# A second local attention whose first tile is projected and rotated among the last batches of the first gated stage

**Profile.** One profiled execution on the slowest core, in us unless ns is written; L12 is line 12 of the kernel. 1 busy time (PEld: TensorE's weight loads), 2 busy tenths in 40 slices (PEclk: granted clock), 3 DMA queues, 4 the chain that ended last, 5 costly groups with the idle time before them and its releaser, 6 DMA issues.

```text
span 538.3 us, 13813 instructions
## 1 busy us (share of the span) xinstructions
PE 496.2 (92%) x5324; PEld 355.8 (66%) x5324; DVE 445.5 (83%) x935; ACT 337.1 (63%) x775; POOL 254.5 (47%) x232
## 2 busy tenths in 40 slices
PE   7679999999984799999999999968999999999993
PEld 3346666666652377777777789925777777768993
DVE  6757778878777999999999867469999999995775
ACT  3445545455532488887888673357888888877452
POOL 4587697769334343342434333133433424332476
PEclk9999999999997899999999999989999999999998
DMA  5400000000000011121211202001111312111002
GB/s 169 133 0 2 2 2 1 3 1 1 2 1 1 20 43 30 36 46 25 46 29 43 47 10 80 1 7 35 42 35 34 89 26 46 30 41 29 6 4 75
DMA packets 21837, 17.19 MB, mean 32 GB/s; under 512 B 9698, under 2 KB 17292, under 8 KB 21772
## 3 DMA queue, kind: packets, MB, share of 16 engines
q1 hardware_dynamic: 21772, 16.31, 12.7%
HBM read 5.69 MB, written 1.05 MB: 13 GB/s over the span
## 4 chain that ended last, share of the span: by engine, by line
PE 51%; POOLq 18%; issue 14%; DVE 7%; POOL 6%; ACT 2%; DMA 0%; DVEq 0%; SPq 0%; ACTq 0%
POOLq L468 15%; PE wide L1444 10%; PE wide L1589 6%; PE bank L1554 5%; PE wide L1533 5%; PE wide L1503 4%; PE wide L1470 4%; PE bank L1444 4%; PE wide L1599 3%; PE bank L1544 2%; PE wide L1521 2%; PE bank L1521 2%; POOL rstd L463 2%; POOLq L462 2%; PE wide L1489 2%
## 5 line engine op out<-in xcount | busy, mean ns | idle before, releaser
L467 POOL TENSOR_TENSOR b_rn<-b_ss,power 128x16 f32<-128x16 f32 x32 | 94.2, 2944 | 157.5 <-DVE b_ss L1088 157.5
L467 POOL TENSOR_TENSOR a_rn<-a_ss,power 128x64 f32<-128x64 f32 x7 | 73.9, 10553 | 19.4 <-DVE a_ss L907 19.4
L1444 PE MATMUL wide<-b_wqkv,hT 128*128 128x512 f32 x128 | 70.8, 644 | 9.9 <-DVE b_ra L839 9.2
L737 ACT ACTIVATE b_p<-wide,b_mx 128x128 f32<-128x128 f32 x256 | 69.3, 389 | 5.7 <-DVE b_mx L1111 5.7
L633 ACT ACTIVATE a_exp<-wide,feat_bias 128x1024 f32<-128x1024 f32 x32 | 35.6, 1114 | 28.2 <-PE wide L1293 28.0
L1316 PE MATMUL wide<-a_f 64*128 64x128 f32 x768 | 51.5, 281 | 0.0
L1316 PEld LDWEIGHTS wide<-a_f 64*128 64x128 f32 x768 | 45.4, 188 | 6.3 <-issue 5.0
L1088 DVE TENSOR_REDUCE b_ss<-b_sq 128x16 f32<-128x1024 f32 x32 | 39.0, 1218 | 12.5 <-ACT b_sq L712 12.5
L1589 PE MATMUL wide<-c_hT,c_w 128*128 128x256 f32 x192 | 46.4, 380 | 0.0
L1533 PEld LDWEIGHTS wide<-b_vb,b_pT 128*64 128x64 f32 x512 | 32.4, 137 | 20.7 <-issue 16.8
L839 DVE TENSOR_TENSOR a_S<-wide,causal 128x1024 f32<-128x1024 f32 x32 | 39.1, 1222 | 8.0 <-PE wide L1316 7.6
(11 more groups left out here) (161 smaller groups left out, 1140.5 us busy)
## 6 DMA issues: line engine op xcount, KB each, us to landing
b_vb<-b_v SPq DMA_DIRECT2D x64, 130.0 KB, 2.4
b_wqkv<-L_ffn_wqkv SPq DMA_DIRECT2D x2, 768.0 KB, 5.2
result<-xn SPq DMA_DIRECT2D x8, 128.0 KB, 1.8
xs<-xs SPq DMA_DIRECT2D x32, 31.8 KB
c_w<-L_ffn_w SPq DMA_DIRECT2D x4, 170.5 KB
x<-L_attn_x SPq DMA_DIRECT2D x1, 512.0 KB, 6.2
b_wo<-L_ffn_wo SPq DMA_DIRECT2D x2, 256.0 KB, 5.9
x<-L_attn_x SPq DMA_DIRECT2D x2, 128.0 KB, 2.3
```

The costliest lines, as they stand in the source:

```text
L467: G.tensor_tensor(out, x, power[:, 0:1].broadcast_to(list(out.shape)), ALU.pow)
L737: last = nc.scalar.activation(b_p[:, h], wide[2][:, h * KEYS:(h + 1) * KEYS], ACT.Exp, bias=b_mx[:, h:h + 1], scale=-1.0)
L1444: return T.matmul(out, hT[:, i // UPS % 2, at:at + P], b_wqkv[:, a * INNER:(a + 1) * INNER], start=True, stop=True)
```

**Old kernel.**

- time, median of 3 runs: 539.77 us (539.69 to 541.01)
- the profiled execution: 540.05 us, span 538.3 us
- mean granted TensorE clock: 0.984
- busy over the span: PE, PEld, DVE, ACT, POOL: 92%, 66%, 83%, 63%, 47%
- 334 to 346 us (12 us of the first gated stage): busy PE, DVE, ACT: 12.00, 6.70, 4.52 us
- 350 to 354 us: busy PE, DVE, ACT: 2.11, 0.95, 2.43 us
- 354 to 358 us: busy PE, DVE, ACT; granted clock: 1.42, 3.90, 1.23 us; 0.89
- 358 to 362 us: busy PE, DVE, ACT; granted clock: 4.00, 3.06, 2.07 us; 0.68
- 380 to 390 us: busy PE, DVE, ACT; granted clock: 10.00, 9.74, 8.12 us; 1.00
- chain of waits, one full-clock gated batch: hidden, turns, hidden, output product: 1.30, 0.22, 1.30, 1.34 us of PE
- chain of waits, one 128-column turn (L1440), one pair of the full-clock projection (L1444): 0.11, 0.86 us of PE
- chain of waits, the last output product (L1599) ends, first turn of the attention begins: 349.9 us
- POOL, pow of one tile's norms (L467) and its minimum (L469): 2.92, 0.25 us

**Computes.**

```python
def _layer(x, wqkv, qs, ksc, wo, lg, lb, w1, b1, w2, b2):
    h = shift_token(x)
    q, k, v = jnp.split(h @ wqkv, 3, axis=-1)          # 128 -> 3 * 512, to 8 heads of 64
    q = l2norm(q) * qs
    k = l2norm(k) * ksc
    q, k = rotary_xpos(q, k)
    x = x + local_attention(q, k, v) @ wo
    h = layernorm(shift_token(x)) * lg + lb
    a, g = jnp.split(h @ w1 + b1, 2, axis=-1)          # 128 -> 2 * 341
    x = x + (a * gelu(g)) @ w2 + b2
    return x

x = x + layernorm(linear_attention(layernorm(x)))
x = x + layernorm(both_layers(layernorm(x)))
```

**Modification.**

- In layer 1 the opening of the attention is issued among layer 0's `c_step(3)` to `c_step(7)`. TensorE turns tile 0 behind `c_step(3)`, projects its queries and keys behind `c_step(4)`, and runs tile 1's turn, tile 1's queries and keys and tile 0's values ahead of `c_step(7)`; tile 0's rotated queries and keys are turned behind it. ScalarE and VectorE have their parts of tiles 0 and 1 between the same steps. `b_step(2)` follows.
- Tile 0 of layer 1 has PSUM homes apart from the gated stage's: its turned input and its queries in `bank[1]`, its keys in the upper half of `wide[2]`. Tile 1's turned input is in `bank[0]`.
- Every output product now has one home, `wide[2][:, 0:256]`, where odd batches had `wide[2][:, 768:1024]`; `c_out(m)` waits until product m-1 is added, where it waited for product m-2. This holds in both layers.
- The load of the exponential table stands ahead of `b_step(1)` on ScalarE, where it stood behind `b_step(0)`.

```diff
--- before.py
+++ after.py
@@ -334,8 +334,17 @@
         def normed_home(m):
             return (wide[1][:, 3 * SEQ:4 * SEQ], wide[2][:, 0:SEQ])[m % STEPS_C] if m % STEPS_C < 2 else bank[0][:, 0:SEQ]
 
-        def product_home(m):
-            return wide[2][:, 3 * SEQ:4 * SEQ] if m % 2 else wide[2][:, 0:SEQ]
+        product_home = wide[2][:, 0:SEQ]
+
+        def hT_home(l, i):
+            if l and i < 2:
+                return (bank[1], bank[0])[i][:, 0:P]
+            return wide[0][:, 0:P]
+
+        def qk_home(l, i, a):
+            if l and i == 0:
+                return wide[2][:, 512:1024] if a else bank[1][:]
+            return wide[1][:, a * INNER:(a + 1) * INNER]
 
         def halves_of(i):
 
@@ -697,20 +706,19 @@
                     b, u = i // UPS % 2, i % UPS
                     act.wait_ge(hT_ps, l * STEPS_B + i + 1)
                     at = u * P
-                    copy(hT[0:64, b, at:at + P], wide[0][0:64, 0:P]).then_inc(hT_sb, 1)
-                    copy(hT[64:P, b, at + 1:at + 1 + P], wide[0][64:P, 0:P]).then_inc(hT_sb, 1)
+                    copy(hT[0:64, b, at:at + P], hT_home(l, i)[0:64]).then_inc(hT_sb, 1)
+                    copy(hT[64:P, b, at + 1:at + 1 + P], hT_home(l, i)[64:P]).then_inc(hT_sb, 1)
 
                 def b_squares_q(i):
                     m = l * STEPS_B + i
                     act.wait_ge(q_ps, m + 1)
                     if m:
                         act.wait_ge(b_ss_ready, m)
-                    nc.scalar.activation(b_sq[:, 0:INNER], wide[1][:, 0:INNER], ACT.Square).then_inc(sqq_sb, 1)
+                    nc.scalar.activation(b_sq[:, 0:INNER], qk_home(l, i, 0), ACT.Square).then_inc(sqq_sb, 1)
 
                 def b_squares_k(i):
                     act.wait_ge(k_ps, l * STEPS_B + i + 1)
-                    nc.scalar.activation(b_sq[:, INNER:2 * INNER], wide[1][:, INNER:2 * INNER],
-                                         ACT.Square).then_inc(sqk_sb, 1)
+                    nc.scalar.activation(b_sq[:, INNER:2 * INNER], qk_home(l, i, 1), ACT.Square).then_inc(sqk_sb, 1)
 
                 def b_values(i):
                     m = l * STEPS_B + i
@@ -807,10 +815,19 @@
                     b_squares_k(0)
                     a_turned_out(last)
                     b_step(1)
-                for k in range(0 if l else 2, TILES + 2):
+                else:
+
+                    c_step(3, 3)
+                    b_shifted(0)
+                    c_step(4, 3)
+                    b_squares_q(0)
+                    b_squares_k(0)
+                    c_step(5, 2)
+                    c_step(6, 1)
+                    nc.scalar.activation(act_none[:], ident[:, 0:1], ACT.Exp)
+                    b_step(1)
+                for k in range(2, TILES + 2):
                     b_step(k)
-                    if l and k == 0:
-                        nc.scalar.activation(act_none[:], ident[:, 0:1], ACT.Exp)
 
                 i = TILES - 1
                 b_weights_turned(i, 1)
@@ -821,13 +838,9 @@
                 c_gelus(m1)
                 b_out_turned(i)
                 c_affine(m1 + 1)
-                for b in range(BATCH - 3):
-                    c_step(m1 + b, 3)
+                for b in range(BATCH if l else 3):
+                    c_step(m1 + b, min(3, BATCH - 1 - b))
                     if l == DEPTH - 1 and b >= 3:
-                        f_scaled(b - 3)
-                for b in range(BATCH - 3, BATCH):
-                    c_step(m1 + b, BATCH - 1 - b)
-                    if l == DEPTH - 1:
                         f_scaled(b - 3)
 
 
@@ -1068,7 +1081,7 @@
                     if a == 0 and m:
                         dve.wait_ge(rot_ready, m)
                     here = slice(a * INNER, (a + 1) * INNER)
-                    mult(b_ra[:, here].rearrange(heads, d=DIM), wide[1][:, here].rearrange(heads, d=DIM),
+                    mult(b_ra[:, here].rearrange(heads, d=DIM), qk_home(l, i, a).rearrange(heads, d=DIM),
                          t_cos[:, at, a].unsqueeze(1).broadcast_to([P, HEADS, DIM])).then_inc(k_rot if a else q_rot, 1)
 
                 def b_sine(i, a):
@@ -1076,7 +1089,7 @@
                     if a and m:
                         dve.wait_ge(rot_sum, m)
                     here = slice(a * INNER, (a + 1) * INNER)
-                    swapped = wide[1][:, here].rearrange(halves, h=HEADS, b=2)[:, :, ::-1, :]
+                    swapped = qk_home(l, i, a).rearrange(halves, h=HEADS, b=2)[:, :, ::-1, :]
                     mult(b_rb[:, here].rearrange(halves, h=HEADS, b=2), swapped,
                          t_sin[:, at, a].rearrange("p (b d) -> p b d", b=2).unsqueeze(1).broadcast_to(
                              [P, HEADS, 2, DIM // 2])).then_inc(k_rot if a else q_rot, 1)
@@ -1184,7 +1197,7 @@
                 def c_added(m, b):
                     dve.wait_ge(xb_ready, m + 1)
                     V.tensor_tensor(xt(xc, b, 0, UPS), xt(xc, b, 0, UPS),
-                                    product_home(m).rearrange("p (u c) -> p u c", u=UPS),
+                                    product_home.rearrange("p (u c) -> p u c", u=UPS),
                                     ALU.add).then_inc(xc_ready, 1)
 
                 def c_step(m, b, ahead):
@@ -1231,7 +1244,21 @@
                     b_sine(1, 1)
                     b_sine(1, 0)
                     a_input2(last)
-                for k in range(0 if l else 2, TILES + 3):
+                else:
+
+                    for b in range(3, 6):
+                        c_step(b, b, min(4, BATCH - 1 - b))
+                    b_step(0)
+                    c_step(6, 6, 1)
+                    b_cosine(0, 0)
+                    b_cosine(0, 1)
+                    b_rotated(0)
+                    b_normalised(0)
+                    c_step(7, 7, 0)
+                    b_squared_norms(1)
+                    b_sine(1, 1)
+                    b_sine(1, 0)
+                for k in range(2, TILES + 3):
                     b_step(k)
                     if k == TILES:
                         if l == 0:
@@ -1245,7 +1272,7 @@
                 c_normalised(m1 + 2)
                 b_added(TILES - 1)
                 c_stats(m1 + 3)
-                for b in range(BATCH):
+                for b in range(BATCH if l else 3):
                     c_step(m1 + b, b, min(4, BATCH - 1 - b))
                     if l == DEPTH - 1 and b >= 1:
                         f_stats(b - 1)
@@ -1437,7 +1464,7 @@
                     if i >= 4:
 
                         pe.wait_ge(o_ready, m - 3)
-                    T.transpose(wide[0][:, 0:P], xc[:, i], ident[:]).then_inc(hT_ps, 1)
+                    T.transpose(hT_home(l, i), xc[:, i], ident[:]).then_inc(hT_ps, 1)
 
                 def b_project(i, a, out):
                     at = i % UPS * P
@@ -1447,16 +1474,16 @@
                 def b_queries(i):
                     m = l * STEPS_B + i
                     pe.wait_ge(hT_sb, 2 * m + 2)
-                    if i:
+                    if i > l:
 
                         pe.wait_ge(q_rot, 2 * m)
-                    b_project(i, 0, wide[1][:, 0:INNER]).then_inc(q_ps, 1)
+                    b_project(i, 0, qk_home(l, i, 0)).then_inc(q_ps, 1)
 
                 def b_keys(i):
-                    if i:
+                    if i > l:
 
                         pe.wait_ge(k_rot, 2 * (l * STEPS_B + i))
-                    b_project(i, 1, wide[1][:, INNER:2 * INNER]).then_inc(k_ps, 1)
+                    b_project(i, 1, qk_home(l, i, 1)).then_inc(k_ps, 1)
 
                 def b_values(i):
                     if 0 < i < 3:
@@ -1593,10 +1620,10 @@
                 def c_out(m):
                     pe.wait_ge(act_ready, (m + 1) * HCH)
 
-                    pe.wait_ge(xc_ready, STEPS_C + m - m % STEPS_C + max(m % STEPS_C - 1, 0))
+                    pe.wait_ge(xc_ready, STEPS_C + m)
                     for u in range(UPS):
                         for c in range(HCH):
-                            last = T.matmul(product_home(m)[:, u * CH:(u + 1) * CH],
+                            last = T.matmul(product_home[:, u * CH:(u + 1) * CH],
                                             c_act[:, m % 2, c, u * P:(u + 1) * P], c_w2[:, c],
                                             start=c == 0, stop=c == HCH - 1)
                     last.then_inc(w2_ps, 1)
@@ -1635,8 +1662,23 @@
                     b_turned(0)
                     pe.wait_ge(masks_ready, 2)
                 else:
+
+                    c_step(3, 3)
+                    b_input_turned(0)
+                    c_step(4, 3)
                     pe.wait_ge(attn_w_loaded, (l + 1) * (ATTN_LOADS * 16))
-                for k in range(0 if l else 2, TILES + 2):
+                    b_queries(0)
+                    b_keys(0)
+                    c_step(5, 2)
+                    c_step(6, 1)
+                    b_input_turned(1)
+                    pe.wait_ge(gelu_sb, STEPS_C)
+                    b_queries(1)
+                    b_keys(1)
```

(4 more changed lines are left out.)

**Predicted.** TensorE bounds the gated stage, no engine is full behind it, and VectorE leads from the rotated tile's turn. 5.2 us at the first maximum less 0.3 us for the single product home gives 4.9 us: 534.9 us, range 533.4 to 537.0.

**Effect.** The kernel now needs 0.96% less time.

The changed kernel takes 535.09 us (median of 6 runs, 534.68 to 536.10) beside 540.43 us of the kernel before on the same chip: ratio 0.9904, 95% interval 0.9889 to 0.9918, so 5.2 us less (4.4 to 6.0). The profiled execution took 535.11 us, span 533.3 us. Engine work is nearly what it was (PE 497.0 us busy against 496.2, DVE 445.3 against 445.5); what went is waiting.

A forecast was written before the change was run, and what follows sets the result against it.

The forecast's parts named there:

- VectorE leads from the turn of the rotated tile on: Opening of the second attention: VectorE's sum of squares, sine, cosine and maximum set the pace, about 4.7 us in all.
- TensorE does all its work as before: Gated stage and second attention: tile 0's norms and rotation move into VectorE's and GpSimd's idle time; TensorE's work stays.
- the end of the eighth output product: End of the first gated stage: the eighth product, which ended at 349.9 us, should end near 355.1 us.
- the start of the turn: Opening of the second attention: the rotated tile's turn starts near 355.5 us, not 360.92 us.
- the end of the first maximum: Second attention on VectorE: the maximum ends near 360.2 us, not 365.35 us, 5.2 us earlier.
- the gain would last behind that point: Behind the first maximum: the pipeline is as before, dense on VectorE then TensorE, so the 5.2 us should stay.
- the moved projections: First gated stage on TensorE: tile 0's turn and two projections add 1.83 us ahead of the seventh output product.
- the stretched projections: Kernel before, behind the gated stage: a projection group took 3.21 us instead of 1.98, at granted clocks 0.89 and 0.68.
- The term that was mis-sized: Last gated stage: the single product home gives back 0.3 us, part of the 0.4 us being hidden in GpSimd's queue.
- The rival told beforehand: Gated stage: blocked gating idles TensorE, lower clock eats 5 us, ending near 540.5 us; chance within 0.3% 0.06, slower 0.03.
- tile 1's shifted input: End of the first gated stage on TensorE: tile 1's turn with its copies takes about 0.8 us, mostly idle.

**Why the prediction was right.**

**The main cause.** The kernel got 5.2 us faster because VectorE's 6.2 us of work on tile 0 of the second attention stood on the path between the gated stage and the attention, with TensorE waiting 3.81 us for a part of it, and now runs inside the gated stage, where VectorE had idle time. With VectorE's five steps (squared norms, sine, cosine, sum, scaling) put back behind the gated stage, everything else as in the changed kernel, and TensorE's wait filled with extra matmuls so that its clock stayed at 1.00, the kernel took 541.36 us, a little more than the kernel before beside it (540.47 us), against 535.09 us with them inside. With only the last three of the five put back, filled likewise, it took 538.95 us. In the traces, 3.87 and 6.19 us of deferred VectorE work put the first maximum of the scores 3.79 and 6.28 us later. That is the shape of one chain on the path. GpSimd's norms of the tile ran beside VectorE's steps and added little: before, VectorE waited 0.20 us for them.

**The sum in the traces.** Counted in one trace of each kernel from the same point of the gated stage to the first maximum, the kernel before takes 25.23 us, and 24.33 us with its wait filled: 0.90 us is the clock. Moving TensorE's projections and not VectorE's work makes that 26.28 us, 1.95 us more. Moving VectorE's work too makes it 20.00 us, 6.28 us less. So the 5.23 us are 0.90 - 1.95 + 6.28.

**What bounds the boundary.** The prediction said that VectorE leads from the turn of the rotated tile on, and that TensorE does all its work as before. Both hold. It put the end of the eighth output product near 355.1 us, the start of the turn near 355.5 us and the end of the first maximum near 360.2 us; the trace shows 354.93, 355.52 and 360.02 us. The gain of 5.2 us up to there is 5.23 us in the traces. It said that the gain would last behind that point, and it does: near the end of the last gated stage it is 5.34 us, before the single product home takes its part.

**Moved projections alone.** The prediction gave the moved projections no gain of their own: they add 1.83 us to a stage that TensorE bounds. The runs confirm both. With only them moved the kernel took 544.28 us against 540.49, and 541.36 us against 540.47 with its clock held up by filling; in the filled traces VectorE's work on tile 0 begins, and the first maximum comes, 1.95 us later than in the kernel before with its wait filled. They are the condition for the rotation's move and not the gain. The load of ScalarE's exponential table, moved ahead by the same change, is none of the gain either: before, it ran from 353.31 to 354.59 us, and ScalarE's copies behind it were done at 355.26 us, inside the wait that TensorE had for VectorE until 356.58 us.

**The clock.** The prediction noted the stretched projections (3.21 us for what takes 1.98) and let them vanish within its 5.2 us, without a term of their own. Filling TensorE's 3.81 us wait in the kernel before, with nothing moved, gave 1.6 us (0.9 to 2.3) by time and 0.9 us at the first maximum by the trace. So about 1 us of the 5.2 by the traces, and up to 2.3 us by the interval of the times, is the half clock that followed the wait; the other 4.3 us in the traces (24.33 - 20.00) are the moved work. The changed kernel's waits there, 0.75, 0.60, 0.63 and 1.12 us, are followed by no fall. The Trainium skill, "TensorE: Matmul & The Clock Gate", section "What's actually happening", says that the clock gate goes by how busy the array has recently been; the traces agree, as the granted clock was 0.52 from 357 to 360 us behind the wait and 1.00 with the wait filled.

**The term that was mis-sized.** Giving every output product the same place in PSUM, so that each waits for the addition of the one before, was put at 0.3 us given back, with part of an addition's 0.4 us hidden in GpSimd's queue. It cost 0.5 us. TensorE idled 0.61 us between the last two products (the addition's 0.42 us and two gaps of 0.04 and 0.15 us beside it, which the prediction left out), the last two additions stood 2.18 instead of 1.64 us apart, and with the alternating homes back in the last stage alone the final GpSimd addition came 0.50 us sooner. GpSimd's queue hid next to nothing (0.04 us of the 0.54), since behind the delayed addition it stood idle 0.43 us for the next variance. At the end of the first gated stage the same home costs nothing: the seventh addition ends at 350.36 us, and TensorE has other work before the eighth product until 353.41 us.

**The rival told beforehand** was that the interleaved instructions would block the gating in the ordered queues and starve TensorE. They did not: TensorE is busy 12.00 us of 12 between 334 and 346 us, before and after, and after it is busy 4.00 us of 4 from 346 to 350 us; the one wait behind that, 0.75 us for tile 1's shifted input, was in the forecast as about 0.8 us. The gating of batch 7 starts at 348.67 us, at once behind tile 0's sine products, and its output product isn't needed before 353.41 us.

**The nearness of the number.** The forecast was 534.9 us, and the changed kernel took 535.09 us. That the two are 0.2 us apart is in part luck: the kernel before came out at 540.43 us beside it, 0.66 us above the 539.77 us that the forecast started from, and the six runs of the changed kernel lie between 534.68 and 536.10 us. The gain, 4.9 us forecast and 5.2 us (4.4 to 6.0) measured, is the fairer comparison.

**Where the expectations of the experiments missed.** With all of tile 0's rotation, or the last three steps of it, put behind the gated stage and nothing filled, the kernel was expected at 541.1 and 538.7 us and took 544.28 and 540.73 us. The cause of the excess was the clock: TensorE waited 6.79 and 4.30 us, the clock fell to 0.50 during the wait and stayed there afterwards. With the waits filled the same orders took 541.36 and 538.95 us.

**What to carry to other kernels.**

Where one stage fills TensorE and leaves VectorE half idle, and the next opens with a VectorE chain for its first tile, start that tile inside the first stage, in buffers that the first stage leaves free. Here the gain was the length of the chain taken off the path (6.28 us), less the delay from TensorE's work that now stands ahead of the stage's last product (1.95 us), and it needed the chain's own instructions moved, not only the matmuls that feed it. Count a buffer merged to make room where its stage drains: here it was free where other work stood between two uses and cost 0.5 us where the last two ran back to back.

**What the runs showed of the hardware that was not expected.**

A long TensorE wait is dearer than itself. With waits of 3.81, 4.30 and 6.79 us the granted clock fell to 0.5, and 0.90, 1.55 and 1.69 us more were lost by the first maximum (25.23 against 24.33 us, 25.34 against 23.79, 27.97 against 26.28). By the ratios of the times, filling the waits gave 1.6, 1.4 and 2.9 us. Waits up to 1.16 us in the same stretches were followed by no fall; no wait between 1.16 and 3.81 us stands in these stretches.

Neither the moment of the fall nor its length follows from the wait in a simple way. By the granted clock of 1 us stretches, it fell about 4.4, 2.1 and 5.4 us after the wait had begun: 0.6 us after the wait of 3.81 us had ended, and inside the other two. It stayed low for about 3.4, 6.8 and 10.2 us. In the last case TensorE was busy 7.53 us of the 8 between 362 and 370 us and still ran at 0.50. What decides the length is open.
